# A graph and attention layer: the pass FQ moved behind V and computed turned, in pairs of tiles

### What is the reference?

```python
Q = _ln(x @ Wq + bq, gq, betaq)
Kc = _ln(x @ Wk + bk, gk, betak)
Vc = _ln(x @ Wv + bv, gv, betav)
phi_Q = jnp.tanh(Q @ Wfq + bfq) + 1.0
phi_K = jnp.tanh(K @ Wfk + bfk) + 1.0
score = jax.nn.softmax(einsum('bhd,bhkd->bhk', q_probe, Kh), axis=-1)   # q_probe: mean of Q
pKw = pK * score[..., None]
KV = jnp.einsum('bhkd,bhke->bhde', pKw, Vh);  Ksum = jnp.sum(pKw, axis=2)
out = einsum('bhqd,bhde->bhqe', pQ, KV) / (einsum('bhqd,bhd->bhq', pQ, Ksum)[..., None] + 1e-06)
a = _ln(out, ga, ba)
h = a + (gelu(a @ W1 + b1) @ W2 + b2)
return h + x          # the graph part, hout @ wdec.T + bdec, is added as well
```

### Which lines change?

The order of the passes becomes Q, K, FK, V, FQ. FQ no longer goes by tiles: in five pairs of tiles a block of 128 x 128 of Wfq stands as weights and 256 tokens move, so phi_Q comes out turned, and ACT's tanh and DVE's plus one write it straight to the store. In the first and last pair the products go by k over all eight sums, in the others sum by sum. A KV step becomes eight fp32 products of phi_K and the scaled V, without their splits. The softmax of the scores is done in V's first two steps. The turns of hout, the last KV step, the KV finish, the 12 last chunks, and tile 0's attention, norm and turn are placed between FQ's products. The core of the diff:

```diff
+        fq_hi_k = [lambda k: W[:, EA + 2 * P * k:EA + 2 * P * (k + 1)], lambda k: xh_all[:, 2 * P * k:2 * P * (k + 1)]]
+        fq_lo_k = [lambda k: W[:, EA + 2 * D + 2 * P * k:EA + 2 * D + 2 * P * (k + 1)],
+                   lambda k: xl_all[:, 2 * P * k:2 * P * (k + 1)]]
+        fq_out = [acc[m % 4 // 2][:, 512 * (m % 2) + 2 * P * (m // 4):512 * (m % 2) + 2 * P * (m // 4 + 1)]
+                  for m in range(KD)]
+        bfq_col = sb("bfq_col", [P, KD])
+
+        def by_k(i):
+            return i in (0, T // 2 - 1)
+
+        def order_of(i):
+            return (0, 4, 1, 5, 2, 6, 3, 7) if by_k(i) else range(KD)
+
...
         LN_STEPS, LN_TAIL = 11, 15
-        PASSES = [("Q", Wq, bq), ("K", Wk, bk), ("FK", Wfk, bfk), ("FQ", Wfq, bfq), ("V", Wv, bv)]
+        PASSES = [("Q", Wq, bq), ("K", Wk, bk), ("FK", Wfk, bfk), ("V", Wv, bv), ("FQ", Wfq, bfq)]
...
+        NQ = T // 2
...
                     t = n - V0
                     if t == 0:
-                        sp.wait_ge(turned, 3 * T)
+                        sp.wait_ge(plus_one, T)
                         for u in range(2):
-                            sp.wait_ge(stored[u], 16 * 2 * T)
+                            sp.wait_ge(stored[u], 16 * 3 * HT)
                     else:
-                        sp.wait_ge(k_lo, t)
+                        sp.wait_ge(kv_done, t)
...
-            for c in range(NCH - KE, NCH):
-                load_chunk(c)
+                    sp.wait_ge(acc_read, V0)
+                    load_row(bias[:, 0, :], ga)
+
+            for i in range(NQ):
+                load_hout(2 * i)
+                if i < NQ - 1:
...
+                    load_raw(NS + 2 * i + 2)
+                if i < 2:
+                    for c in (2 * i, 2 * i + 1):
+                        load_chunk(KD * NP + c)
+                if i < NQ - 1:
+                    load_raw(NS + 2 * i + 3)
+                if i == 0:
+                    sp.dma_start(gain_v, gv.partition_broadcast(P)).then_inc(gv_loaded, 16)
+                    sp.wait_ge(acc_read, NS)
+                    sp.dma_start(beta_v, betav.partition_broadcast(P)).then_inc(gv_loaded, 16)
+                if i == 1:
+                    sp.wait_ge(kv_done, T)
+                    load_row(bsum, b2)
+                    load_row(xf, bdec)
+                if i == 2:
+                    sp.wait_ge(kv_read, 2)
+                    load_row(bias[:, 1, :], ba)
+                    for c in (4, 5):
+                        load_chunk(KD * NP + c)
+                if i < NQ - 1:
+                    load_hout(2 * i + 1)
...
+                    sp.wait_ge(ho_split, t)
+                    load_ho(t)
                 if not is_last(t, T):
                     wait_alone(sp, s1_ready, t + 1)
+                    if isinstance(t, int) and t == 0:
+                        for m in range(2):
+                            sp.wait_ge(stored[m], 16 * (3 * HT + NQ))
                     load_pq(t + 1)
...
                 if t > 0:
-                    dve.wait_ge(v_lo, t)
+                    dve.wait_ge(kv_done, t)
...
-            def values_low(t):
-
-                dve.wait_ge(v_hi, t + 1)
-                if t > 0:
-                    dve.wait_ge(kv_done, t)
-                dve.tensor_tensor(v_low, sv_raw, v_high.bitcast(F32), ALU.subtract).then_inc(v_lo, 1)
 
...
                     if kind_of(q) == "FK":
                         scores_out(q)
+                    if n == V0:
+                        softmax_part(0)
                     step_sum(q)
+                    if n == V0:
+                        softmax_part(1)
+                    if n == V0 + 1:
+                        softmax_part(4)
...
+            def plus_ones(i, half):
+                dve.wait_ge(tanh_done, T + KD * i + 4 * half + 4)
+                if by_k(i):
+                    mm = ot[:, :, :].rearrange("p u (a b) -> p u a b", a=2)[:, :, :, 2 * P * half:2 * P * (half + 1)]
+                else:
+                    mm = ot[:, :, 512 * half:512 * (half + 1)]
+                dve.tensor_scalar(mm, mm, 1.0, None, ALU.add).then_inc(fq_plus, 1)
+
...
+            def pair(i):
+
+                if i < 2:
+                    tail_low(KD * NP + 2 * i)
+                    tail_low(KD * NP + 2 * i + 1)
+                if i == 0:
+                    x_table()
+                    kv_final()
+                if i == NQ - 1:
+                    def two_chunks():
+                        tail_low(KD * NP + 5)
+                        tail_low(KD * NP + 6)
+
+                    tail_low(KD * NP + 4)
+                    attention_norm(0, two_chunks)
+                    for c in (7, 8):
+                        tail_low(KD * NP + c)
+                    a_low(0)
+                    for c in (9, 10):
+                        tail_low(KD * NP + c)
+                for half in range(2):
+                    plus_ones(i, half)
+                if i == NQ - 1:
+                    tail_low(KD * NP + 11)
...
+            def pair_high(i, h):
+                n = NS + 2 * i + h
+                act.wait_ge(raw_loaded[h], 16 * (HT + n // 2 + 1))
+                if i == 0:
+                    act.wait_ge(edge_used, NG)
+                elif i == 1:
+                    act.wait_ge(acc_ready, NS)
+                else:
+                    act.wait_ge(fq_sum, KD * (i - 1))
+                act.copy(fq_hi[i % 2][:, :, h, :], raw[:, h, :].rearrange("p (j c) -> p j c", c=P)).then_inc(x_hi, 1)
+
+            def pair_tanh(i, n):
+                m, at_ = order_of(i)[n], KD * i + n
+                act.wait_ge(fq_sum, (at_ | 1) + 1 if by_k(i) else at_ + 1)
+                if n == 0:
+                    for u in range(2):
+                        act.wait_ge(stored[u], 16 * (3 * HT + i))
+                        act.wait_ge(kv_done, T)
+                act.activation(ot[:, :, m * P:(m + 1) * P], fq_out[m].rearrange("p (u c) -> p u c", c=P), ACT.Tanh,
+                               bias=bfq_col[:, m:m + 1]).then_inc(tanh_done, 1)
+
+            def pair_store(i):
+                act.wait_ge(fq_plus, 2 * i + 2)
+                for u in range(2):
+                    act.dma_start(phiqT_d[2 * i + u, :, :], ot[:, u, :]).then_inc(stored[u], 16)
 
...
 
-            act.wait_ge(side_stored, 16 * (KD + T))
+            tail_high(C0)
+            tail_high(C0 + 1)
+            hout_out(0)
+            for h in range(2):
+                pair_high(1, h)
+            hout_out(1)
+            for n in range(KD):
+                pair_tanh(0, n)
+            pair_store(0)
+            for i in range(1, NQ - 1):
+                for n in range(KD):
+                    pair_tanh(i, n)
+                    if n == 0:
+                        hout_out(2 * i)
+                    if i == 1 and n in (1, 3):
+                        tail_high(C0 + 2 + n // 2)
+                    if n in (2, 4):
+                        pair_high(i + 1, n // 2 - 1)
+                    if n == 5:
+                        hout_out(2 * i + 1)
+                pair_store(i)
+            tail_high(C0 + 4)
+            hout_out(T - 2)
+            tail_high(C0 + 5)
+            tail_high(C0 + 6)
             act.wait_ge(x_scaled, 1)
             apply_a(0)
+            tail_high(C0 + 7)
+            hout_out(T - 1)
+            tail_high(C0 + 8)
             a_high(0)
-            scale_x(0, 0)
+            tail_high(C0 + 9)
+            tail_high(C0 + 10)
+            for n in range(KD):
+                pair_tanh(NQ - 1, n)
+            tail_high(C0 + 11)
+            pair_store(NQ - 1)
...
             def kv_step(t):
 
-                u = t % 2
-                pe.wait_ge(k_lo, t + 1)
-                pe.wait_ge(v_lo, t + 1)
+                pe.wait_ge(phik_loaded, 16 * (t + 1))
+                pe.wait_ge(sv_ready, t + 1)
                 if t == 0:
-                    pe.wait_ge(evac_a, 3 * T)
-                    pe.wait_ge(evac_d, 3 * T)
+                    pe.wait_ge(evac_a, 2 * T)
+                    pe.wait_ge(evac_d, 2 * T)
                     pe.wait_ge(soft_dve, 9)
                 for region, j0, nj in kv_acc:
                     for j in range(nj):
-                        to, jj = region[:, j * KB:(j + 1) * KB], slice((j0 + j) * P, (j0 + j + 1) * P)
-                        pair = slice((j0 + j) * KB, (j0 + j + 1) * KB)
-                        pe.matmul(to, k_high[u][:, jj], v_high[:, pair], start=t == 0 and j == 0, stop=False,
-                                  skip_group_check=True)
-                        pe.matmul(to, k_high[u][:, jj], v_low[:, pair], start=False, stop=False, skip_group_check=True)
-                        last = pe.matmul(to, k_low[u][:, jj], v_high[:, pair], start=False, stop=t == T - 1,
-                                         skip_group_check=True)
+                        last = pe.matmul(region[:, j * KB:(j + 1) * KB], phik_in[:, (j0 + j) * P:(j0 + j + 1) * P],
```

(195 more changed lines are left out.)

186 lines of the change are left out of this document (80 added, 106 removed).

### What does the profiler show before the change?

One profiled execution on the slowest core, in us unless ns is written; L12 is line 12 of the kernel. 1 busy time (PEld: TensorE's weight loads), 2 busy tenths in 40 slices (PEclk: granted clock), 3 DMA queues, 4 the chain that ended last, 5 costly groups with the idle time before them and its releaser, 6 DMA issues.

```text
span 1495.8 us, 18980 instructions
## 1 busy us (share of the span) xinstructions
PE 1332.4 (89%) x6831; PEld 1129.6 (76%) x6831; DVE 865.3 (58%) x1804; ACT 621.2 (42%) x907; POOL 467.8 (31%) x345
## 2 busy tenths in 40 slices
PE   3699999999999999999989995289999944999996
PEld 3588777778888888888868884268888844999985
DVE  4466378866666534555235444556776646767662
ACT  2233355556565545545334333123233220555562
POOL 0000056555564556666323331111221201122111
PEclk9799999999999999999999996589999965999999
DMA  4444366777876676777443532513323223688884
GB/s 154 139 159 151 120 204 187 204 200 236 237 231 197 197 204 197 218 225 203 129 154 125 172 106 77 160 43 99 126 91 98 74 82 126 202 239 255 258 251 77
DMA packets 85114, 246.92 MB, mean 165 GB/s; under 512 B 16294, under 2 KB 31432, under 8 KB 85034
## 3 DMA queue, kind: packets, MB, share of 16 engines
q1 hardware_dynamic: 46736, 139.86, 28.3%
q0 software_dynamic: 20624, 69.53, 19.4%
q10 hardware_dynamic: 17674, 36.48, 6.5%
HBM read 181.90 MB, written 63.93 MB: 164 GB/s over the span
## 4 chain that ended last, share of the span: by engine, by line
PE 71%; DVE 10%; issue 7%; DMA 6%; ACT 3%; POOL 1%; ACTq 0%; POOLq 0%; SPq 0%; DVEq 0%
PE acc L2193 9%; PE acc L2194 9%; PE acc L2196 9%; PE acc L2372 2%; PE acc L2373 2%; PE mB L2088 2%; PE acc L2374 2%; PE mB L2087 2%; PE tp L2074 2%; DMA kv_sb<-in_L_gnn_wenc_dram 2%; DMA kv_sb<-in_L_gnn_lin_weight_dram 1%; PE mB L2276 1%; PE mB L2278 1%; PE mB L2277 1%; PE tp L2362 1%
## 5 line engine op out<-in xcount | busy, mean ns | idle before, releaser
L2193 PE MATMUL acc<-W,xh_all 128*128 128x512 f32 x800 | 322.2, 403 | 0.0
L2194 PE MATMUL acc<-W,xh_all 128*128 128x512 f32 x800 | 314.5, 393 | 0.0
L2196 PE MATMUL acc<-W,xl_all 128*128 128x512 f32 x800 | 248.7, 392 | 0.0
L678 POOL DMA_INDIRECT W<-h_d,edge_cols x170 | 167.8, 987 | 171.4 <-PE mB L2088 128.7
L667 POOL TENSOR_TENSOR xl_all<-raw,xh_all 128x1024 fp32r<-128x1024 f32 x50 | 120.1, 2403 | 307.1 <-ACT xh_all L1672 301.7
L1009 DVE SCALAR_TENSOR_TENSOR W<-W,edge_cols 128x500 fp32r<-128x500 f32 x170 | 114.3, 736 | 115.3 <-ACT W L1739 115.1
L2196 PEld LDWEIGHTS acc<-W,xl_all 128*128 128x128 f32 x800 | 151.3, 189 | 32.8
L2193 PEld LDWEIGHTS acc<-W,xh_all 128*128 128x128 f32 x800 | 152.3, 190 | 31.2 <-issue 1.0
L2194 PEld LDWEIGHTS acc<-W,xh_all 128*128 128x128 f32 x800 | 152.3, 190 | 30.1 <-issue 0.5
L1739 ACT ACTIVATE W<-W,edge_cols 128x500 fp32r<-128x500 f32 x170 | 106.5, 703 | 103.0 <-PE mB L2088 101.2
L924 DVE TENSOR_TENSOR W<-wraw,W 128x1024 fp32r<-128x1024 f32 x48 | 74.6, 1564 | 44.0 <-ACT W L1635 43.9
(11 more groups left out here) (403 smaller groups left out, 2998.6 us busy)
## 6 DMA issues: line engine op xcount, KB each, us to landing
wraw<-in_L_ffn_w_dram SPq DMA_DIRECT2D x32, 512.0 KB
raw<-xT_d SPq DMA_DIRECT2D x30, 512.0 KB, 3.6
za<-in_L_ffn_w_dram SPq DMA_DIRECT2D x16, 512.0 KB
zn<-in_L_ffn_w_dram SPq DMA_DIRECT2D x16, 512.0 KB
xT_d<-ot ACTq DMA_DIRECT2D x10, 512.0 KB, 2.6
qT_d<-ot ACTq DMA_DIRECT2D x10, 512.0 KB, 5.0
kT_d<-ot ACTq DMA_DIRECT2D x10, 512.0 KB, 4.2
raw<-kT_d SPq DMA_DIRECT2D x10, 512.0 KB, 4.7
```

What stands on the lines that cost most here:

```text
L678: nc.gpsimd.indirect_dma_start(rows_at(v, k).bitcast(F32), None, h2_d[:, :], bass.IndirectOffsetOnAxis(ap=src_t[:, c:c + 1].bitcast(U32), ...
L2193: pe.matmul(to, xh[u][:, xk], slot_hi(s, 512 * h, 512 * h + 512), start=k == 0, stop=False)
L2194: pe.matmul(to, xh[u][:, xk], slot_lo(s, 512 * h, 512 * h + 512), start=False, stop=False)
L2196: last = pe.matmul(to, xl[u][:, xk], slot_hi(s, 512 * h, 512 * h + 512), start=False, stop=k == KD - 1)
```

### What were the times without the change?

| what | value |
|---|---|
| median of 3 runs | 1496.81 us (1495.74 to 1503.34) |
| profiled execution: its own time, its span | 1497.37 us, 1495.8 us |
| mean granted TensorE clock | 0.939 |
| busy: PE, DVE, ACT, POOL | 1332.4 (89%), 865.3 (58%), 621.2 (42%), 467.8 (31%) us |
| PE busy in tenths, 40 slices of 37.4 us | 3699999999999999999989995289999944999996 |
| granted clock in tenths, same slices | 9799999999999999999999996589999965999999 |
| waits of PE for DVE in 480 to 1000 us, at L2170 (KV products, for v_low) | 18.8 us in 5 waits, longest 10.2 |
| the same at L2233 (attention, for the KV finish), one wait | 19.2 us |
| the same at L2248 (the turn of a tile's norm) | 11.3 us in 2 waits, longest 10.5 |

### Faster or slower?

Faster: a run takes 3.6% less time than it did.

The kernel after the change takes 1444.41 us (median of 4 runs, 1443.56 to 1446.74), the kernel before 1496.91 us beside it: a ratio of 0.9643, 95% interval 0.9614 to 0.9673, or 53 us less. The profiled execution of after has a span of 1443.2 us (before 1495.8), and a mean granted clock of 0.950 (0.939). The time lies in the stated range; the forecast gain of 77 us came out at 53.

A forecast was written before the change was run, and what follows sets the result against it. TensorE was taken to set the pace, except where a chain behind V held it up. Savings of 68, 9, 11 and 9 us less 2 made 95; less 18 for new waits, 77: 1420 us, range 1398 to 1450.

The forecast's parts named there:

- The stretch behind V: From V's last products to the first W1 product, 74.7 us of waiting on a chain; about 68 us go.
- The waits of the KV products: KV products waiting for v_low: 18.8 us less 10.2 us already counted between V and W1, giving 9 us.
- The KV products: In the passes, a tile's KV products fall from 2.70 to 1.8 us as fp32; ten tiles give 9 us.
- FQ's ten turns: In the FQ pass, ten turns of 1.11 us vanish, giving 11 us.
- FQ's narrow products: In FQ, 960 products of 256 columns replace 480 of 512: 114 against 112 us, 2 us lost.
- The 18 us taken off for new waits: Estimated loss: bank waits at first and last pair, tile 0's norm wait in the last pair, a later tile 1.
- That wait for phi_Q: Tile 1 comes later, its phi_Q loading only once the last pair is stored; part of the 18 us, unsized alone.
- Two readings ahead of the sum: TensorE busy in nine tenths of every FQ and V slice; twelve weight chunks share DVE and ACT with the last pair.
- The strongest way to slower: FQ's narrow products don't hide weight loads: 78 us more, plus 25 us of chain, 1523 us; slower given 0.03.

### Why was the prediction right in its direction, and wrong in its sum?

The main cause of the 53 us is that work on which TensorE waited no longer stands between the last pass and the final steps, or inside V's last step. Three runs show it. With tile 0's chain (KV finish, attention, norm and turn) put back behind FQ's last product, and all else as changed, the kernel took 1465.23 us: 20 of the 53 us gone. With the last four wdec chunks put back there as well it took 1475.97 us: 31 gone. With the fp32 KV products alone in the old kernel it took 1472.25 us, 26 us less than the old kernel beside it (1498.61 us). The two parts, chain with chunks and KV products, come to 57 us, 4 more than the whole change, so they overlap and can't simply be added. With chain and chunks put back 22 us of gain stay, no more than the KV products alone give; so these runs show no gain of the new order of the passes or of FQ in pairs by themselves. They are what makes room for the chain, but neither was tried alone.

The time came within 1398 to 1450 us, 24 us over the 1420 forecast, because the range reached 30 us upwards; the terms of the sum were off by some 26 us together, each that missed towards too much gain. So the range held by its width.

- **The stretch behind V, said to lose 68 of its 74.7 us.** The mechanism was right: the first W1 product now follows FQ's last product at once. The size was not. The stretch was cut at 903.4 us, in the middle of V's last step, and ended at 978.1; the true gap behind V's last product (924.7 us) was 53.4 us. The first 21.3 us were V's last step: about 9.5 us of ordinary work, which stays (a V step took 14.3 us, of which 4.8 were over; I had left some 1.3 us for V's last products), and about 12 us of a 7.9 us wait with the half clock behind it. With 9.5 us for V's work and 4.7 us for KV, attention and turn, 60 us could go, not 68.
- **The waits of the KV products, said to give 9 us more.** Counted twice. Of their 18.8 us, 10.2 us (ahead of 934.97) and 7.9 us (ahead of 916.71) lay in that same stretch; only 0.7 us stood before it. This is the step that failed most plainly: I subtracted the longest wait alone, and didn't ask where the second one lay.
- **The KV products, said to give 9 us.** As forecast: a KV step went from 2.70 to 1.70 us, and nine of the ten lie outside the gap, 9 us.
- **FQ's ten turns, said to give 11 us.** They are gone, but were worth some 8 us. The 1.11 us was the length of the turn of a tile's norm in the chain of the trace, and its end overlaps what follows: in the old FQ pass a turn started at 641.00 and the next product at 641.78 us, 0.78 us later.
- **FQ's narrow products, said to cost 2 us.** 960 products at 0.121 us are 116 us. The old wide ones took 1.36 us for six (two of them start at 841.23 and the same two of the next k at 842.59 us), so 480 took 109 us, not 112: I had measured across the first product behind a KV step, which is slower. The cost is 7 us.
- **The 18 us taken off for new waits.** Too little by 2 to 3. Tile 0's step alone grew by 14.4 us, from 24.5 to 38.9 us, because attention 1 waited 13.9 us for tile 1's phi_Q; new waits of 2.8, 2.2, 1.6 and 1.5 us stand at FQ's start, at the softmax in V, at a split of x and at tile 0's turn, while the wait at the leftover edges shrank from 7.0 to 5.0 us. That wait for phi_Q was named ahead, but as one of three. With tile 1's load moved ahead of the load of x, and freed of the last pair's store, the kernel took 1439.33 us, 5 us less by the times and 7 by the ratios to the old kernel, and the wait was 6.7 us.

With these sizes the sum is 60 + 9 + 8 + 1 - 7 = 71 us, less 20.5 us of net new waits (14.4 + 2.8 + 2.2 + 1.6 + 1.5 - 2.0): 50.5, against 53 measured. Where the last 2 to 3 us come from stays open.

Two readings ahead of the sum were off without touching it. TensorE is not busy in nine tenths of every slice of the old FQ and V passes: slice 20, with the 7.0 us wait at the leftover edges, has eight. And the last pair shares DVE and ACT with eight weight chunks, not twelve.

The strongest way to slower that was named, narrow FQ products that don't hide their weight loads and take 0.2 us each, didn't happen: they run at 0.121 us. They leave little room, though: in the FQ pairs weight loads are busy for 123.9 of 128.3 us, against 111.3 of 142.8 us in the old FQ pass. The Trainium skill, Perfetto Trace Analysis, section "Identifying the Most-Contended Engine", takes the busy share of LDWEIGHTS, beside the share of peak arithmetic and not that of busy matmuls, as the measure of TensorE's headroom; these rows agree, as PE is near full in both passes (135.8 of 142.8 and 124.1 of 128.3 us) and only the share of the loads, 78 and 97%, tells them apart.

That a split on ACT came late is told by rows too: in the old kernel V's copy, at 914.06 us, stood behind chunk copies, two of which waited 5.0 and 1.1 us for their loads. The Trainium skill, TensorE: Matmul & The Clock Gate, section "Architectural detail: the array is 16× 32×32, not 1× 128×128", says that ACT and DVE take their queues strictly in order; the trace agrees.

Not tried: the order of the passes or FQ in pairs alone, and a kernel with the last pair's tanhs and store ahead of the wdec chunks.

### What carries over to other kernels?

Before a stretch of low use is priced, cut it at events of the bounding engine (its last product, its first one behind the gap), and give each wait inside it to one term only. When a chain is hidden beside other work, follow what the next stage loads: here tile 1's phi_Q was loaded only behind the last pair's store, which stood behind chunk copies that waited for their loads, and a fifth of what was won (13.9 of 67 us) went into that one wait. A split on an engine that takes its work in order can cost more than its own time, as what stands ahead of it may wait for a transfer: here 7.9 us of TensorE's time.

### What did the runs show of the hardware?

The KV products of 130 columns cost by their recorded instructions, not by their type: in fp32r 24 instructions took 2.70 us, in fp32 eight products are 16 recorded instructions and took 1.70 us up to the next product's start, about 0.11 us for each in both, hardly less than an fp32r product of 256 columns (0.121 us). An fp32r product of 512 columns took 0.227 us. The Trainium skill, TensorE: Matmul & The Clock Gate, section "LDWEIGHTS (loading the stationary operand)", gives a weight load as its columns / 1.2 in ns, an estimate of 107 ns for 128 columns. The spacing of 0.11 us lies just above that, but the loads of the KV products are recorded with 187 to 192 ns each, and at half clock the fp32r ones stood 0.21 us apart; so these rows don't show that the load sets the spacing.

The load of a tile of phi_Q took 4.6 us in the kernel after, beside loads of x and hout but with no chunk in flight, and 8.4 us beside a wdec chunk where it was moved forward. Attention 1 ran at a granted clock of 0.50 both times, the lower of the two levels, in 2.96 us behind an idle time of TensorE of 13.9 us and in 2.97 us behind one of 6.7 us; in the kernel before, where products stood directly ahead of it, the same twelve instructions were recorded with 1.50 us, at a granted clock of 1.00.
